# Graph layer with experts: who takes the expert results out of PSUM, who adds the bias, and when the scatters start

## What was changed

- Constants: the first piece of scatter positions covers 56 columns and no longer 112. The records are read back in two DMAs, 56 columns and the rest, each with its semaphore.
- The two bias rows that the vector engine adds to XN and X are first copied to PSUM (bias_row) and read from there. The zeroing of AG goes from a memset of the vector engine to five activations of ScalarE with scale 0.
- The expert results leave PSUM through the vector engine, which adds `b2` on the way (rowv, loaded late by four broadcasts); ScalarE keeps only the GELUs and the exps. Each softmax piece of the vector engine is cut in two, `scores` before the exp and `shares` behind it, and set between the results.
- The load of the corrected rows is issued by ScalarE.
- In the combine, the products with the turned gates and `eb2` go, and so do their transposes. TensorE sums six (tile, expert) pairs of a group with diagonal matrices of gates, the vector engine the other ten; before it was two and fourteen.

```diff
+BACK = (slice(0, 56), slice(56, CH))
...
-STARTS = ((0, 8 * BATCH), (8 * BATCH, C1))
+STARTS = ((0, 4 * BATCH), (4 * BATCH, C1))
...
+ON_PE = ((0, 3), (0, 2), (1, 3), (2, 3), (2, 2), (3, 3))
...
-            sp.dma_start(REC[:, 0:CH, :], recs.rearrange("(p c) f -> p c f", p=P)).then_inc(recs_back, 16)
+            for some, landed in zip(BACK, recs_back):
+                sp.dma_start(REC[:, some, :], recs.rearrange("(p c) f -> p c f", p=P)[:, some, :]).then_inc(landed, 16)
...
+            sp.wait_ge(bn_go, 3 + 2 * PARTS_N)
+            for e in range(NE):
+                sp.dma_start(rowv[:, e, :], A["L0_ffn_b2"][e].partition_broadcast(P)).then_inc(biases_in, 16)
...
-            sp.wait_ge(corr_out, 16)
-            sp.dma_start(carried, corr[0:NP, :].rearrange("(t p) f -> p t f", p=P)).then_inc(corr_in, 16)
+            sp.wait_ge(corr_ready, 1)
...
+                if j == BACK[1].start:
+                    gp.wait_ge(chunks_ready, 2)
...
+            for n in range(PARTS_N):
+                act.wait_ge(fx_added, PART * n + PART)
+                act.activation(AG[:, PART * n:PART * n + PART, :].rearrange("p t d -> p (t d)").rearrange("p (a b) -> p a b", b=P),
+                               ones[:, :].unsqueeze(1).to_broadcast([P, PART * KT, P]), ACT.Copy, scale=0.0).then_inc(ag_zeroed, 1)
+
+            for part, some in enumerate(BACK):
+                act.wait_ge(recs_back[part], 16)
+                act.activation(POSI[:, some], REC[:, some, 0], ACT.Copy).then_inc(chunks_ready, 1)
...
-            def emit(g, e, tiles):
-                for h in range(2 if tiles == 4 else 1):
-                    n, place, b = (2 * e + h, (2 * e + h) % 4, h) if tiles == 4 else (e, e, e % 2)
-                    width = 2 * D if tiles == 4 else D
-                    act.wait_ge(eo_done, 4 + 8 * g + n + 1)
-                    if g < KEPT:
-                        act.wait_ge(y_out[place], 16 + 32 * g + 16 * (e // 2))
-                        keep = y_ring[place][:, 0:width]
-                    else:
-                        keep = results(g, e)[:, 2 * h:2 * h + width // D, :].rearrange("p t d -> p (t d)")
-                    act.activation(keep, B[4 + b][:, 0:width], ACT.Copy).then_inc(eo_out, 1)
-
-            def moe(g, tiles, between={}):
-                gelus(g, 0, tiles)
+            def hidden(g, tiles, behind={}):
                 for e in range(NE):
-                    if e + 1 < NE:
-                        gelus(g, e + 1, tiles)
-                    emit(g, e, tiles)
-                    if e in between:
-                        piece(between[e])
+                    gelus(g, e, tiles)
+                    if e in behind:
+                        piece(behind[e])
+
...
-            moe(0, 4)
+            hidden(0, 4)
             for g in range(1, GROUPS - 1):
-                moe(g, 4)
-                piece(g - 1)
-            moe(GROUPS - 1, 4, {1: 4, 2: 5, 3: 6})
-            moe(GROUPS, 1)
+                hidden(g, 4, {3: g - 1})
+            hidden(GROUPS - 1, 4, {2: 4, 3: 5})
+            piece(6)
+            hidden(GROUPS, 1)
             act.wait_ge(carry_go, 4)
             act.activation(weight, weight, ACT.Exp, scale=-1.0).then_inc(esc_done, 1)
+            act.wait_ge(corr_out, 16)
+            act.dma_start(carried, corr[0:NP, :].rearrange("(t p) f -> p t f", p=P)).then_inc(corr_in, 16)
...
-                width = 4 * P if g < GROUPS else P
-                act.wait_ge(gt_done, i + 1)
                 if i >= 2:
                     act.wait_ge(gb_done, i - 1)
-                act.activation(gT[i % 2][:, 0:width], B[i % 2][0:NE, 0:width], ACT.Copy).then_inc(gt_out, 1)
-                if i == 0:
-                    act.wait_ge(eo_done, 4 + 8 * GROUPS + NE)
-                for j in range(0, 4 if g < GROUPS else 1, 2):
-                    act.activation(diag[i % 2][:, j // 2, :], ident[:, :], ACT.Copy,
-                                   scale=gates[:, 4 * g + j, 3:4]).then_inc(diag_ready, 1)
+                for n, (j, e) in enumerate(ON_PE):
+                    if 4 * g + j < T:
+                        act.activation(diag[i % 2][:, n, :], ident[:, :], ACT.Copy,
+                                       scale=gates[:, 4 * g + j, e:e + 1]).then_inc(diag_ready, 1)
...
+            diagonals = 0
...
-                for j in range(4 if g < GROUPS else 1):
+                some = [(n, j, e) for n, (j, e) in enumerate(ON_PE) if 4 * g + j < T]
+                for n, j, e in some:
+                    diagonals = diagonals + 1
+                    pe.wait_ge(diag_ready, diagonals)
                     o = B[2 + 2 * (i % 2) + j // 2][:, D * (j % 2):D * (j % 2) + D]
-                    last = mm(o, gT[i % 2][:, P * j:P * j + P], eb2[:, :], start=True, stop=(j % 2 == 1))
-                    if j % 2 == 0:
-                        diags = diags + 1
-                        pe.wait_ge(diag_ready, diags)
-                        last = mm(o, diag[i % 2][:, j // 2, :], results(g, 3)[:, j, :], start=False, stop=True)
+                    alone = j % 2 == 1
+                    last = mm(o, diag[i % 2][:, n, :], results(g, e)[:, j, :], start=(e == 3), stop=(alone or e == 2))
                 last.then_inc(gb_done, 1)
...
-            v(tt(XN[:, :, :], XN[:, :, :], rowv[:, 0, :].unsqueeze(1).to_broadcast([P, T, D]), ALU.add))
+            bias_row = B[7][:, 192:192 + D]
+            v(cp(bias_row, rowv[:, 0, :]))
...
-                    tt(X[:, t, :], X[:, t, :], rowv[:, 1, :], ALU.add).then_inc(bias_added, 1)
+                    tt(X[:, t, :], X[:, t, :], bias_row, ALU.add).then_inc(bias_added, 1)
...
+            v(cp(bias_row, rowv[:, 1, :]))
...
-            v(ve.memset(AG, 0.0))
+            ve.wait_ge(ag_zeroed, PARTS_N)
...
-            ve.wait_ge(recs_back, 16)
-            v(cp(lo16, REC[:, 0:CH, 1]))
+            ve.wait_ge(recs_back[0], 16)
+            v(cp(lo16[:, BACK[0]], REC[:, BACK[0], 1]))
             pick(0)
             pick(1)
+            ve.wait_ge(recs_back[1], 16)
+            v(cp(lo16[:, BACK[1]], REC[:, BACK[1], 1]))
...
+            def emit(g, e, halves=range(2)):
+                tiles = 4 if g < GROUPS else 1
+                for h in halves if tiles == 4 else range(1):
+                    n, place, b = (2 * e + h, (2 * e + h) % 4, h) if tiles == 4 else (e, e, e % 2)
+                    wide = 2 if tiles == 4 else 1
+                    ve.wait_ge(eo_done, 4 + 8 * g + n + 1)
+                    if g < KEPT:
+                        ve.wait_ge(y_out[place], 16 + 32 * g + 16 * (e // 2))
+                        keep = y_ring[place][:, 0:wide * D].rearrange("p (t d) -> p t d", d=D)
+                    else:
+                        keep = results(g, e)[:, 2 * h:2 * h + wide, :]
+                    tt(keep, B[4 + b][:, 0:wide * D].rearrange("p (t d) -> p t d", d=D),
+                       rowv[:, e, :].unsqueeze(1).to_broadcast([P, wide, D]), ALU.add).then_inc(eo_out, 1)
+
+            ve.wait_ge(biases_in, 16 * NE)
+            for e in range(NE):
+                emit(0, e)
             ve.wait_ge(carry_done, 1)
...
-            for k, (c0, c1) in enumerate(PIECES):
+            def scores(k):
...
+            def shares(k):
...
+            for g in range(1, GROUPS - 1):
+                emit(g, 0)
+                emit(g, 1)
+                scores(g - 1)
+                emit(g, 2)
+                emit(g, 3)
+                shares(g - 1)
+            last = GROUPS - 1
+            emit(last, 0)
+            scores(4)
+            emit(last, 1)
+            shares(4)
+            scores(5)
+            emit(last, 2)
+            shares(5)
+            emit(last, 3, (0,))
+            scores(6)
+            emit(last, 3, (1,))
+            shares(6)
...
+                emit(GROUPS, e)
...
-                        if e < 3 or j % 2 == 1:
+                        if (j, e) not in ON_PE:
```

## The computation

```python
x = x + gnn(xn, src, dst, edge_weight, ...) + mix(xn[None], ...)[0]      # 50000 edges
x = x + ffn(_layernorm(x)[None], ...)[0]

# gnn: support = x @ W;  agg = segment_sum(edge_weight[:, None] * support[src], dst);  tanh(batch norm)
# mix: attention, then m = gelu(h2 @ W1 + b1) @ W2 + b2, m + fx
# ffn: a graph attention over 32768 edges and one loop per node gives the gates of 4 experts
e = leaky_relu(a_src[src] + a_dst[dst])
alpha = softmax of e over the edges of one dst
scores = layernorm(segment_sum(h[src] * alpha, dst) + b_gat), mean over heads
topk_s, topk_i = top_k(scores, 2);  w = softmax(topk_s)
for ei in range(4):
    g = where(topk_i == ei, w, 0).sum(-1)
    out = out + g[..., None] * (gelu(x @ W1[ei] + b1[ei]) @ W2[ei] + b2[ei])
```

## Where the time went without the edit

| | us |
|---|---|
| time, median of 3 | 1702.32 (1702.2 to 1702.64) |
| the profiled execution: its time | 1709.15 |
| its span | 1707.4 |
| busy in it: PE / DVE / ACT / POOL | 1277.6 / 1130.8 / 507.6 / 1134.4 |
| first scatter, first gather of the segment stage | at 48.06, at 577.05 |
| last MLP matmuls (start, length) | at 552.05, 3.72 |
| experts, stretch 1230 to 1560: PE busy of 330 | 324.27 |
| last gather of the second graph issued | at 1568.55 |
| DMA share in 1597.5 to 1630 | 1.03 of 16 engines (276 GB/s) |
| combine, stretch 1653 to 1707: PE / DVE busy of 54 | 47.43 / 44.89, PE clock 0.50 |

### One profiled run, no edit

One profiled execution on the slowest core, in us unless ns is written; L12 is line 12 of the kernel. 1 busy time (PEld: TensorE's weight loads), 2 busy tenths in 40 slices (PEclk: granted clock), 3 DMA queues, 4 the chain that ended last, 5 costly groups with the idle time before them and its releaser, 6 DMA issues.

```text
span 1707.4 us, 19212 instructions
## 1 busy us (share of the span) xinstructions
PE 1277.6 (75%) x4677; PEld 786.5 (46%) x4677; DVE 1130.8 (66%) x3533; ACT 507.6 (30%) x986; POOL 1134.4 (66%) x1166
## 2 busy tenths in 40 slices
PE   0007892899999388777777788893899999999428
PEld 0006641455556144444444444562756666666413
DVE  7985548888897689999789999767501102223268
ACT  0004420211122244444344434323332333333210
POOL 2677777777777677777777777740577777775500
PEclk9999965899999579999779999756599999999655
DMA  5001300000000233333333333372012121221632
GB/s 156 8 2 33 105 2 2 2 3 2 2 2 3 69 102 104 104 106 103 104 105 103 103 104 106 105 85 82 9 35 60 47 73 35 61 61 35 178 95 68
DMA packets 97746, 109.33 MB, mean 64 GB/s; under 512 B 41558, under 2 KB 81012, under 8 KB 97652
## 3 DMA queue, kind: packets, MB, share of 16 engines
q0 software_dynamic: 43520, 62.08, 15.9%
q1 hardware_dynamic: 44204, 41.79, 7.7%
q10 hardware_dynamic: 9928, 4.38, 1.0%
HBM read 85.14 MB, written 23.03 MB: 63 GB/s over the span
## 4 chain that ended last, share of the span: by engine, by line
PE 54%; DVE 22%; DMA 8%; issue 5%; ACT 4%; POOL 4%; DVEq 2%; SPq 1%; ACTq 0%; POOLq 0%
PE bank L975 10%; PE bank L964 9%; PE bank L910 9%; DMA RT<-table,POSI 7%; PE bank L882 5%; PE bank L872 5%; PE bank L891 4%; POOL RT L540 2%; ACT RT L654 2%; DVE X L1750 2%; DVE RR L1339 2%; PE bank L850 2%; PE bank L814 2%; DVE RR L1338 1%; PE bank L812 1%
## 5 line engine op out<-in xcount | busy, mean ns | idle before, releaser
L540 POOL DMA_INDIRECT RT<-table,POSI x440 | 425.1, 966 | 140.6 <-PE bank L910 72.9
L530 POOL DMA_INDIRECT recs<-RS,POSI x392 | 399.0, 1018 | 160.4 <-issue 123.2
L910 PE MATMUL bank<-RT 128*128 128x256 f32 x880 | 333.2, 470 | 113.7 <-ACT RT L654 60.3
L654 ACT ACTIVATE RT<-RR,RS 128x128 f32<-128x128 f16 x440 | 230.0, 525 | 330.9 <-PE bank L910 326.5
L554 POOL DMA_INDIRECT RR<-table,SRCSI x256 | 249.1, 973 | 81.7 <-issue 81.7
L910 PEld LDWEIGHTS bank<-RT 128*128 128x128 f32 x880 | 164.8, 220 | 243.5 <-ACT RT L654 149.9
L1338 DVE TENSOR_SCALAR RR<-iota,K,VAL 128x256 f16<-128x256 f16 x516 | 185.4, 359 | 9.6 <-PE bank L872 8.5
L1339 DVE TENSOR_SCALAR RR<-iota,K,KI 128x256 f16<-128x256 f16 x516 | 190.9, 370 | 0.0
L964 PE MATMUL bank<-XN,RQ 128*128 128x512 f32 (+1 forms) x448 | 183.0, 564 | 9.6 <-ACT RT L694 9.2
L975 PE MATMUL bank<-RQ,RT 128*128 128x256 f32 x800 | 176.1, 379 | 0.0
L975 PEld LDWEIGHTS bank<-RQ,RT 128*128 128x128 f32 x800 | 151.8, 190 | 28.2 <-issue 8.6
(11 more groups left out here) (386 smaller groups left out, 1698.6 us busy)
## 6 DMA issues: line engine op xcount, KB each, us to landing
RT<-table,POSI POOLq DMA_INDIRECT x440, 2.7
recs<-RS,POSI POOLq DMA_INDIRECT x392, 2.1
y_dram<-ring_n SPq DMA_DIRECT2D x20, 256.0 KB, 2.2
y_dram<-ring_t SPq DMA_DIRECT2D x20, 256.0 KB, 2.2
RQ<-in_L_ffn_W SPq DMA_DIRECT2D x2, 2048.0 KB, 11.7
RR<-table,SRCSI POOLq DMA_INDIRECT x256, 2.4
RQ<-y_dram SPq DMA_DIRECT2D x8, 512.0 KB, 7.7
RR<-y_dram SPq DMA_DIRECT2D x8, 512.0 KB, 11.7
```

Of the source, the lines that this page charges most:

```text
L530: gp.indirect_dma_start(recs, at_index(POSI, c), REC[:, c, :], None).then_inc(scattered[h], 16)
L540: gp.indirect_dma_start(ROWS[j % 16], None, table1, at_index(POSI, j)).then_inc(slot[j % 16], 16)
L654: act.activation(SW[j % 8], of_chunk[j // BUNCH % 2][:, :, j % BUNCH], ACT.Copy, scale=REC[:, j:j + 1, 2]).then_inc(sw_ready, 1)
L910: mm(B[j // 2 % 4][:, 0:D], SW[j % 8], ROWS[j % 16], start=(j % 2 == 0), stop=(j % 2 == 1)).then_inc(seg_done, 1)
```

## Forecast, written ahead of the run

No single engine was taken to bound the kernel: four successive stretches each had their own limit. Their gains, 12.5 + 3.5 + 6 + 7.5 = 29.5 us, gave 1673 us, 8 times in 10 between 1664 and 1683 us.

## Measured

The edit saved 1.4% of the run time.

The kernel went from 1702.48 us (median of 4, 1702.2 to 1703.7) to 1679.68 us (median of 4, 1677.86 to 1681.23): 22.8 us less, ratio 0.9864 with a 95% interval of 0.985 to 0.9879.

The account below looks back on a forecast made before the run.

Parts of the forecast that it names:

- the scatters: GpSimd's 392 scatters before the segment stage: stall, small adds and first scan shrink, first gather about 12.5 us earlier.
- the experts: Expert stage: waits for ScalarE go, but gathers hold the last softmax piece, so the last tile starts about 3.5 us earlier.
- the carries: Load of corrected rows before the merge: issued some 8 us earlier from ScalarE's queue, sharing saturated DMA engines, about 6 us.
- the combine: Final combine: groups of 7.55 us fall to 6.6 us; six groups and the earlier first one give about 7.5 us.
- a GpSimd scatter stretched to 6.43 us: Scatter under the vector engine's bias add: with the row in PSUM the stretch should go, about 5.5 us.
- The halved first piece: Start of the scatters: halves a 5.99 us scan and shortens ranking, less a longer counting pass, about 5 us.
- the small bias adds: Bias adds under the scatters: reading the row from PSUM should give some 1 us.
- the zeroing that moved to ScalarE: AG's memset, moved to ScalarE in the scatter stretch: should fit inside the 12.5 us gain.
- the gathers of the second graph: Expert stage: gathers issued until 1568.55 us at 1.25 us each hold the last softmax piece, limiting the gain to 3.5 us.
- the rival that ended at 1723 us: Experts: pieces waiting for gathered rows hold up five groups' results by 10 us each, 50 us; slower given 0.04.
- six products of 1.1 us at half clock: Combine on TensorE: six products make 6.6 us a group, against 5.8 us on the vector engine.

Follow-up runs that it names:

- the scatter part alone: Kernel before with only the smaller first piece, bias rows in PSUM, AG zeroed by ScalarE and read-back in halves: 1694.2 us, ratio 0.9943.

## Review

### Why the prediction was right, and where three of its terms were not

The prediction was 1673 us, range 1664 to 1683, and the time 1679.7 us: right in direction and inside the range, 6.7 us off the likeliest case. Its sum was 12.5 us for the scatters, 3.5 for the experts, 6 for the carries (the load of the corrected rows) and 7.5 for the combine, 29.5 in all. Measured were 22.8; by stages of the profiles 8.7, 4.6, minus 2.5 and 11.1. So it is partly luck that the total lay inside the range: the combine gave 3.6 us more than forecast and hid part of the 8.5 us that the carries gave less. Two parts of the change make nearly all of it: the new combine is worth 12.6 us (the kernel after with the combine of before took 1692.3 us against 1679.7), and the scatter part alone makes the kernel before 10 us faster (1694.2 against 1704.4 us). No run put the experts alone back; by subtraction they and the load bring about nothing together, and by stages 2 us.

- *Scatters, 12.5 us: the mechanism was right, the size too high.* The forecast named a GpSimd scatter stretched to 6.43 us by a vector add with both operands in SBUF. With the bias rows put back into SBUF and nothing else changed, one scatter took 6.89 us under an add of unchanged 6.82 us, and the kernel took 1689.5 us, 8 to 10 us more than after. The halved first piece started the scatters 4.9 us earlier, as said. But the second piece grew from 280 to 336 columns, its adds in SBUF grew too, and they run under scatters: in the first 100 us the scatters lost 7.4 us over their spacing of 1.265 us, before 3.3. That return of 4.1 us was missing from the sum. The longer adds (9.52 us in all, before 8.31) do not explain it by themselves; four scatters of 1.99 to 3.05 us lie under them where there were two of 2.00 and 2.48 us, and why is open. The other way, the small bias adds, put at 1 us, are worth about 4: with the rows in SBUF the scatters lost 10.0 us from 310 us on, in PSUM 6.1. Last, the zeroing that moved to ScalarE did not fit in as forecast: it ran until 562.2 us, ahead of the conversion of the positions, which cost about 2 us. No run put the piece sizes or the zeroing back alone. The first gather came 9.7 us earlier.
- *Experts, 3.5 us: about right in size, one of its reasons not seen.* TensorE's experts ended 13.3 us earlier after starting 8.7 us earlier, 4.6 us gained; the stage took 356.0 to 358.2 us in the five runs with the new experts and 360.6 to 362.2 in the three with the old. The waits for ScalarE between groups shrank (the first one of group 5 from 1.09 us to 0.40). The forecast held the last tile back by the gathers of the second graph, and no wait for them is seen before the last softmax piece: the last gather was issued at 1551.43, and the vector engine went from the piece before and an expert result straight to the last piece at 1554.58. The last tile waited 2.78 us for ScalarE, whose exp for that piece stands ahead of the tile's GELUs. The results taken by the vector engine never held TensorE up: the rival that ended at 1723 us did not come.
- *Carries, 6 us: this step failed.* The forecast was that the load of the corrected rows, issued earlier from ScalarE's queue, would land about 6 us earlier relative to the rest. From the end of the correcting scatter to the merge it took 23.9 us before (11.5 until the load's issue, 12.3 for the load) and 26.7 us after (4.8 and 21.9). Put back on SyncE's queue it took 23.3 us and the kernel 1679.1 us, the same as after. What the wait in the queue cost before, the load now pays among the result loads: the DMA share was 1.09 while it was under way (1590.84 to 1612.75). With the result loads of groups 0 and 1 held until it had landed, it took 12.7 us and the kernel 1673.1 us. The Trainium skill says in "DMA: Bandwidth & Descriptors", section "Issuing engines are not separate DMA queues", that DMAs started by the scalar, sync or gpsimd engine run on the same 16 DMA engines and interleave; the 21.9 us agree.
- *Combine, 7.5 us: this step failed, to the good side.* The forecast let TensorE bound a group at 6.6 us, six products of 1.1 us at half clock. The price of a product was too high: at a granted clock of 0.50 six of them took 5.46 us, 0.9 us each, and 5.49 us in a later group of the run with the load back on SyncE, where the next group still started after 5.92 us. So the vector engine with ten accumulations was the limit at either clock, at 5.9 us a group, which the forecast had worked out as 5.8 and then set aside. The clock also rose to 1.00 in the second group, where it had been 0.50 all through the old combine, and six products then took 2.86 us; it fell back in between, and the pace stayed the same. The stage took 38.8 us where it had taken 49.9.
- *One trace.* Part of the forecast for the scatters rested on one profile, whose scatters ended 4.8 us later than those of a second profile of the same kernel.

On the stall, the Trainium skill states in "SBUF — State Buffer", section "Who interferes with whom", that a vector instruction with at most one SBUF input, outside the 2-port modes, does not contend with GpSimd; the scatters of 0.96 us under the add from PSUM agree. The same section states that a vector instruction with two SBUF inputs contends with a GpSimd instruction that reads SBUF; the scatters take their positions from SBUF (POSI), and 6.43 and 6.89 us agree. But it also infers that a `tensor_tensor` does not hold up descriptor generation; here a scatter issued by GpSimd took 6.43 and 6.89 us under one, so for the float32 form with both inputs in SBUF the measurement decides.

### What to carry to other kernels

Where GpSimd issues a long row of indirect DMAs, look for single ones that are stretched, see what the vector engine runs at that moment, and move one operand of that instruction into PSUM: here the copy of 0.42 us took the stall out of an add of 6.82 us. A transfer that is urgent is not made early by a queue of its own while bulk loads are in flight; hold back the bulk that is needed last. When work moves from one engine to another, price it from rows of the same instruction and work out both engines: here a product was put at 1.1 us and took 0.9 at half clock, and that alone decided which engine was the limit. Look also at what stands behind moved work in the list of the engine that takes it: here the zeroing held up the positions of the first gather by 2 us.

### What the runs showed of the hardware that was not expected

TensorE's clock did not follow its busy time. With the old combine it was busy 12.00 of 12.00 us and stayed at a granted clock of 0.50 for the whole stage, about 50 us; with the new one, busy 5.47 of 6.00 us in the first stretch, it was at 0.94 in the second and at 1.00 in the third, and at 0.51 again from 1655.90 to 1659.30, after a stretch of 6 us with 2.86 busy. Both followed an idle stretch of about 51 us. What differed in the work: the old one has in every group four products whose stationary side has only 4 rows (the turned gates) and four transposes, and its weight loads are busy 5.75 of 12 us; in the new one every product has 128 rows, and weight loads are busy 4.42 of 6 us. Which of these moves the clock was not separated by a run and stays open.

The length of a kernel's run also varied by what happened between two engines: of two profiles of the same kernel one spans 6.5 us more, and 4.8 us of it lie in the scatters, most of it where single ones were stretched by 1.7 and 2.7 us under adds of the MLP.
